# Keys of two attentions projected feature-major and stacked through DRAM

## The edit

In the first and third attention keys are no longer turned on TensorE. `project_keys` multiplies the weight's turned matrix (its rows put in another order on the host) with the context, so that features stand on the partitions and tokens run along; the third attention makes a second product with partner features for the rotation. The three bf16 parts of a whole batch (`k_part`) are stored to a DRAM tensor that was cleared at the start, with a row for every pair of feature and head, and are fetched back as the six terms of the stacked tile `KS`, which now has three buffers. This happens one pipeline step ahead of the turn of the queries. The two attentions' steps are written out instead of looped. The experts' weights are loaded in the second attention, and one part of the expert routing (`experts_of_blocks`, `share_of_sum`) comes later, with the comparisons of `at_place` made as one operation for eight tiles. In the diff `...` marks what is left out.

```diff
+SLOTS = 3
+K_TERMS = (0, 1, 2, 0, 1, 0)
+K_SPLITS = {"a0": 2, "a1": 4}
+STORES = 2
...
+        self.stacked = ctx
+        turned = not ctx
         seq = [("xT", "f", "act"), ("Q0", "w", "dve")] + ([] if ctx else [("cT", "f", "act")])
-        seq += [("m", "b", "dve"), ("K0", "w", "act"), ("qk", "f", "dve" if rope else "act"), ("o1", "d", "dve")]
+        seq += [("m", "b", "dve")] + ([("K0", "w", "act")] if turned else [])
+        seq += [("qk", "f", "dve" if rope else "act"), ("o1", "d", "dve")]
         seq += [(f"S{n}", "w", "dve") for n in range(half // 2)]
-        seq += [("Q1", "w", "dve"), ("K1", "w", "dve"), ("o2", "d", "act")]
+        seq += [("Q1", "w", "dve")] + ([("K1", "w", "dve")] if turned else []) + [("o2", "d", "act")]
         seq += [(f"S{n}", "w", "dve") for n in range(half // 2, half)]
         seq += [("o3", "d", "dve"), ("v", "w", "act")]
         seq += [(f"S{n}", "w", "dve") for n in range(half, 2 * half)]
+        seq += [] if turned else [("kk", "k", "dve")]
         self.seq = seq
...
+    if unrolled:
+        for b in range(-3, B + 1):
+            peeled(b)
+        return
...
 
         def first_context(sp, L, par):
-            sp.dma_start(xcT[par][:, S:2 * S], ctx_in[par]).then_inc(A[L.name][f"ctx{par}"], 16)
+            sp.dma_start(ctxT[par][:], ctx_in[par]).then_inc(context_in[par], 16)
+
+        def earlier(L):
+            return 0 if L.name == "a0" else B
+
+        def k_at(L, f, k):
+            return (2 * B if L.rope else 0) + K_SPLITS[L.name] * f.idx + k
+
+        def stack_keys(sp, L, f):
+
+            s = A[L.name]
+            base = 16 * STORES * PARTS * (earlier(L) + f.idx)
+            n = K_SPLITS[L.name]
+
+            def store(k):
+                if k == 0:
+                    sp.wait_ge(k_high, earlier(L) + f.idx + 1)
+                else:
+                    sp.wait_ge(k_split, k_at(L, f, n - 2 + k))
+                for j in range(2):
+                    lo = 2 * P * k + P * j
+                    sp.dma_start(k_parts[f.par][lo:lo + P].rearrange("(f h) t -> f h t", h=2)[:, j, :],
+                                 k_part[64 * j:64 * j + 64, k, :]).then_inc(k_out, 16)
+
+            def fetch(k):
+                for t in range(TERMS):
+                    if K_TERMS[t] == k:
+                        sp.dma_start(KS[L.slot(f)][16 * t:16 * t + 16], k_parts[f.par][2 * P * k:2 * P * (k + 1)].rearrange(
+                            "(r h) t -> r h t", h=H)).then_inc(keys_in[f.par], 16)
+
+            store(0)
+            if f.idx >= SLOTS:
+                sp.wait_ge(s["st"], f.of(8, -8 * (SLOTS - 1)))
+            for k in range(PARTS):
+                sp.wait_ge(k_out, base + 16 * STORES * (k + 1))
+                if k + 1 < PARTS:
+                    store(k + 1)
+                fetch(k)
...
+            sp.wait_ge(zeroed, 4)
+            for T in k_parts:
+                sp.dma_start(T.rearrange("(n p) t -> p n t", p=P), bcast(zero_row[:].bitcast(BF16), 1, T.shape[0] // P))\
+                    .then_inc(keys_zeroed, 16)
...
                 if L.name == "f0":
+                    load_experts(sp)
                     blocks_sp(sp)
                 else:
                     s = A[L.name]
-                    if n == 0:
-                        load_experts(sp)
-                    else:
+                    if n:
...
-                    with sp.Fori(0, B // 2 - 1) as r:
-                        for par in range(2):
-
-                            sp.wait_ge(s["w_ready"], Batch(r, par).of(L.fills("w"), L.filled("v")))
-                            sp.dma_start(xcT[par][:, S:2 * S], ctx_in[bass.ds(2 * r + (2 + par), 1)].rearrange(
-                                "b d t -> d (b t)")).then_inc(s[f"ctx{par}"], 16)
+                    if n == 0:
+                        sp.wait_ge(keys_zeroed, 2 * 16)
+                    for b in range(B):
+                        f = Batch(b // 2, b % 2)
+                        stack_keys(sp, L, f)
+                        if n == 0 and f.first():
+
+                            sp.wait_ge(ksel_set, 1)
+                            for T in KS[1:SLOTS]:
+                                sp.dma_start(T[MROW:P], KS[0][MROW:P]).then_inc(ksel_set, 16)
+                        if b + 2 < B:
+
+                            if b:
+                                sp.wait_ge(s["w_ready"], f.previous().of(L.fills("w"), L.filled("v")))
+                            sp.dma_start(ctxT[(b + 2) % SLOTS][:], ctx_in[b + 2]).then_inc(context_in[f.par], 16)
 
             queues_sp(sp)
...
+            def add_turned_keys(f):
+
+                pool.wait_ge(s["k_dve"], f.of(1, 1))
+                pool.tensor_tensor(k_s, k_s, k_t, ALU.add).then_inc(k_split, 1)
+
+            def split_keys(f):
+
+                n = K_SPLITS[L.name]
+                pool.wait_ge(k_high, earlier(L) + f.idx + 1)
+                if L.rope:
+                    pool.tensor_tensor(k_rest, k_s, k_part[:, 0], ALU.subtract).then_inc(k_split, 1)
+                    pool.wait_ge(k_split, k_at(L, f, 2))
+                else:
+                    pool.wait_ge(s["k_dve"], f.of(1, 1))
+                pool.tensor_copy(k_part[:, 1], k_rest).then_inc(k_split, 1)
+                pool.wait_ge(k_split, k_at(L, f, n - 1))
+                pool.tensor_tensor(k_part[:, 2], k_rest, k_part[:, 1], ALU.subtract).then_inc(k_split, 1)
+
...
+                if L.stacked:
+                    pool.wait_ge(s["high"], f.of(1, 1))
+                    pool.tensor_tensor(pairs(rest), pairs(qk_s), slots[:, :, 0, :], ALU.subtract).then_inc(s["split"], 1)
+                    return
...
+                    act.activation(slots[:, :, 0:3, :], bcast(pairs(qk_s), 2, 3), ACT.Copy).then_inc(s["high"], 1)
+                    return
                 q, k = view_qk(qk_s, 0, hd), view_qk(qk_s, 1, hd)
...
+            def high_keys(f):
+
+                if L.rope:
+                    act.wait_ge(k_split, k_at(L, f, 1))
+                    src = k_s
+                else:
+                    src = item(f, "kk")[:, 0:S]
+                if earlier(L) + f.idx:
+                    act.wait_ge(k_out, 16 * STORES * PARTS * (earlier(L) + f.idx))
+                act.activation(k_part[:, 0], src, ACT.Copy).then_inc(k_high, 1)
 
...
+            def keys(f):
+
+                bank = item(f, "kk")
+                if L.rope:
+                    if not f.first():
+                        dve.wait_ge(k_split, k_at(L, f, 0))
+                    for half_of, (to, col) in enumerate(((k_s, 0), (k_t, 1))):
+                        last = dve.scalar_tensor_tensor(to, bank[:, half_of * S:(half_of + 1) * S], bias_cols[:, col:col + 1],
+                                                        turn_t[:, half_of, :], ALU.add, ALU.mult)
+                    last.then_inc(s["k_dve"], 1)
+                    return
+                if not f.first():
+                    dve.wait_ge(k_split, k_at(L, f, 0))
+                dve.wait_ge(k_high, earlier(L) + f.idx + 1)
+                dve.tensor_tensor(k_rest, bank[:, 0:S], k_part[:, 0], ALU.subtract).then_inc(s["k_dve"], 1)
+
+            def rotate_queries(f):
+
+                tab = rope_t[:, 16:16 + 2 * TPB * hd].rearrange("p (c i d) -> p c i d", c=2, d=hd)
+                bank = item(f, "qk")[:, 0:S].rearrange("p (i h d) -> p i h d", i=TPB, d=hd)
+                over = lambda T, lo, hi: bcast(T[:, :, lo:hi], 2, H)
+                if not f.first():
+                    dve.wait_ge(s["split"], f.of(3, 0))
+                to_s, to_t = [T[:, 0].rearrange("p i (h d) -> p i h d", d=hd) for T in (qk_s, qk_t)]
+                dve.tensor_tensor(to_s, bank, over(tab[:, 0], 0, hd), ALU.mult).then_inc(s["rope"], 1)
+                for me, you in ((0, 4), (4, 0)):
+                    dve.tensor_tensor(to_t[:, :, :, me:me + 4], bank[:, :, :, you:you + 4], over(tab[:, 1], me, me + 4),
+                                      ALU.mult).then_inc(s["rope"], 1)
+                dve.wait_ge(s["rope"], f.of(3, 3))
+                dve.sem_inc(s["f_dve"], 1)
...
+                if b.known and b.turn == 0 and b.idx == 2:
+
+                    experts_of_blocks(dve, then)
+                    dve.sem_inc(placed, 1)
+                    share_of_sum(dve, then)
...
             for c, to in enumerate(at_place):
-                for t in range(8):
-                    last = dve.tensor_scalar(to[:, t, :], place_b[:], place_f[:, 8 * c + t:8 * c + t + 1], None, ALU.is_equal)
-                last.then_inc(at_places, 1)
-            if n == 0:
-                experts_of_blocks(dve, then)
-                share_of_sum(dve, then)
+                dve.tensor_tensor(to, place_f[:, 8 * c:8 * c + 8].unsqueeze(2).broadcast_to([P, 8, P]),
+                                  place_b[:].unsqueeze(1).broadcast_to([P, 8, P]), ALU.is_equal).then_inc(at_places, 1)
...
+            def project_keys(at):
+                g = at.g
+                bank = claim("kk", at)
```

(100 more changed lines are left out.)

111 lines of the change are left out of this document (66 added, 45 removed).

## The computation

```python
def attention(q_in, ctx, Wq, Wk, Wv, Wo):        # 16 heads
    qh = (q_in @ Wq.T).reshape(8, 256, 16, hd).transpose(0, 2, 1, 3)
    kh = (ctx @ Wk.T).reshape(8, 256, 16, hd).transpose(0, 2, 1, 3)
    vh = (ctx @ Wv.T).reshape(8, 256, 16, hd).transpose(0, 2, 1, 3)
    probs = softmax(mask(qh @ kh.T / sqrt(hd)))
    return (probs @ vh).transpose(0, 2, 1, 3).reshape(8, 256, -1) @ Wo.T

# x (8, 256, 128), ctx_1024 (8, 256, 128), float32
# 1: hd 8, strictly causal, biases on v and output
x = x + L0_xattn(layernorm(x), ctx_1024, ctx_1024)
# 2: RMS norm, causal self-attention of width 64 (hd 4, rotary), then eight
#    experts of inner width 256, the best two per token
x = x + L0_ffn(layernorm(x))
# 3: hd 8, no mask, rotary (rotate_half) on q and k, biases on q, k, v, output
x = x + L1_xattn(layernorm(x), ctx_1024, ctx_1024)
# 4: eight experts of inner width 512, the best two per token, queues of 640
x = x + L1_ffn(layernorm(x))
```

## Baseline

| what | value |
|---|---|
| time, median of 3 runs | 915.27 us (913.24 to 916.07) |
| the profiled execution's own time | 916.48 us |
| its span in the trace | 914.8 us |
| granted TensorE clock, mean of the span | 0.869 of full speed |
| TensorE matmul busy | 659.3 us (72%) |
| VectorE busy | 537.0 us (59%) |
| GpSimd busy | 394.0 us (43%) |
| ScalarE busy | 385.1 us (42%) |
| chain that ended last, by engine | TensorE 47%, VectorE 22%, issue 11%, GpSimd 7%, DMA 6%, ScalarE 5% |
| one step of the first attention, from the same piece of the chain | 80.28 to 99.13 us |
| one step of the third attention, from the same matmul | 605.61 to 627.53 us |

### Profiler output for the unedited kernel

One profiled execution on the slowest core, in us unless ns is written; L12 is line 12 of the kernel. 1 busy time (PEld: TensorE's weight loads), 2 busy tenths in 40 slices (PEclk: granted clock), 3 DMA queues, 4 the chain that ended last, 5 costly groups with the idle time before them and its releaser, 6 DMA issues.

```text
span 914.8 us, 17622 instructions
## 1 busy us (share of the span) xinstructions
PE 659.3 (72%) x5777; PEld 454.0 (50%) x5778; DVE 537.0 (59%) x1425; ACT 385.1 (42%) x656; POOL 394.0 (43%) x598
## 2 busy tenths in 40 slices
PE   1699998836988888535777804888898876199970
PEld 1566766614656665332444403455565545067650
DVE  4878777626788775673333343888888735701113
ACT  1276666522665666213333302456556541033320
POOL 2355564433455443515777613232222001367772
PEclk9999999966899999657999955699999985589995
DMA  7600000000000000101111260000000001021115
GB/s 242 211 8 8 12 6 2 1 1 0 1 2 1 0 2 2 35 12 32 49 47 47 34 188 8 7 6 8 6 6 6 2 1 47 15 47 44 46 46 150
DMA packets 33249, 31.74 MB, mean 35 GB/s; under 512 B 4663, under 2 KB 27530, under 8 KB 33188
## 3 DMA queue, kind: packets, MB, share of 16 engines
q1 hardware_dynamic: 28068, 21.48, 8.0%
q0 software_dynamic: 5120, 9.46, 4.2%
HBM read 21.48 MB, written 10.49 MB: 35 GB/s over the span
## 4 chain that ended last, share of the span: by engine, by line
PE 47%; DVE 22%; issue 11%; POOL 7%; DMA 6%; ACT 5%; SPq 1%; POOLq 0%; DVEq 0%; ACTq 0%
DVE row_max L1015 6%; PE OT L1531 6%; PE W L1477 5%; PE ST L1755 3%; PE W L1459 3%; PE ST L1508 3%; PE ST L1711 3%; ACT PT L790 3%; PE W L1425 2%; PE W L1480 2%; PE OT L1766 2%; POOL PT L584 2%; PE W L1766 2%; DMA PT<-token_rows,in_from 1%; PE W L1566 1%
## 5 line engine op out<-in xcount | busy, mean ns | idle before, releaser
L1015 DVE TENSOR_REDUCE row_max<-W 128x4 f32<-128x512 f32 (+1 forms) x320 | 204.9, 684 | 63.0 <-PE W L1480 43.9
L1477 PE MATMUL W<-KS,QS 96*128 96x256 bf16 (+1 forms) x768 | 134.2, 269 | 26.4 <-DVE KS L1007 7.4
L790 ACT ACTIVATE PT<-ST,exp_shift 128x768 f32<-128x768 f32 x128 | 109.8, 898 | 35.3 <-PE ST L1510 35.1
L1477 PEld LDWEIGHTS W<-KS,QS 96*128 96x128 bf16 x768 | 72.7, 102 | 68.2 <-issue 14.0
L1531 PE MATMUL OT<-PT,VA 128*32 128x256 f32 (+1 forms) x1536 | 89.2, 350 | 14.5 <-POOL PT L581 7.2
L1508 PE MATMUL ST<-QS,KS 128*128 128x256 bf16 x384 | 84.6, 280 | 3.5 <-DVE QS L1034 2.3
L1480 PE MATMUL W<-const_b 128*128 128x128 bf16 x512 | 85.2, 228 | 0.0
L543 POOL TENSOR_TENSOR qk_s<-qk_s,qk_t 128x256 f32<-128x256 f32 (+1 forms) x16 | 15.9, 994 | 140.0 <-DVE qk_t L980 140.0
L790 ACT ACTIVATE PT<-ST 128x1024 f32<-128x1024 f32 x64 | 62.8, 1021 | 26.8 <-PE ST L1512 26.7
L1459 PE MATMUL W<-const_b,parts 128*96 128x128 bf16 x640 | 58.2, 241 | 13.4 <-POOL parts L569 9.2
L1531 PEld LDWEIGHTS OT<-PT,VA 128*32 128x32 f32 x1536 | 40.4, 109 | 50.9 <-POOL PT L581 11.9
(11 more groups left out here) (218 smaller groups left out, 1378.9 us busy)
## 6 DMA issues: line engine op xcount, KB each, us to landing
w_sb<-block_out SPq DMA_DIRECT2D x16, 256.0 KB, 4.4
xcT<-in_ctx SPq DMA_DIRECT2D x16, 128.0 KB, 2.3
w_sb<-in_L_ffn_w SPq DMA_DIRECT2D x2, 1024.0 KB, 6.9
cf_sb<-in_L_ffn_c_fc SPq DMA_DIRECT2D x1, 2048.0 KB, 14.9
token_rows<-tokens SPq DMA_DIRECT2D x8, 256.0 KB, 2.3
block_out<-zero_row SPq DMA_DIRECT2D x1, 2048.0 KB, 9.0
out<-X SPq DMA_DIRECT2D x4, 256.0 KB, 2.3
const_f<-const_c SPq DMA_DIRECT2D x1, 720.5 KB, 7.8
```

The lines of the kernel that those rows point to most:

```text
L790: act.activation(PT[p % 4][:, :, 0:L.cols], ST[p % 2][:, :, 0:L.cols], ACT.Exp, bias=exp_shift[:] if L.causal else 0.0, scale=L.scale).the ...
L1015: dve.tensor_reduce(row_max[:, i, h:h + k], bank[:, 0:k * t].rearrange("p (h t) -> p h t", t=t), AX.X, ALU.max).then_inc(s["w_dve"], 1)
L1477: last = pe.matmul(bank[:, j * t:(j + 1) * t], QS[m.par][0:MROW, h // L.per_group, i * P:(i + 1) * P], KS[m.par][0:MROW, h, 0:t], start=Tr ...
```

## Expected

No single engine was full: waits pass between TensorE, the busiest, VectorE's row maxima, ScalarE and, in the first attention, GpSimd's last split. 17 + 12 + 3 + 1 - 2 = 31 us saved, so 884 us, range 868 to 904.

## Timing with the edit

Faster: a run takes 1.7% less time than it did.

The changed kernel took 900.62 us (median of 4 runs, 897.97 to 902.89) against 915.67 us before (913.24 to 917.35, 4 runs): a ratio of 0.983, 95% interval 0.9802 to 0.9857. That is 15 us, where 31 us had been forecast. Two of the four runs show a mean granted clock of 0.872 to 0.876 and took 898 to 899 us; the other two, one of them the profiled one, show 0.863 to 0.864 and took 902 to 903 us.

A forecast was written before the change was run, and what follows sets the result against it.

The forecast's parts named there:

- I count 2.1 us a step, 17 us over eight: First attention: fewer transposes, projections and splits, no masked key copies or loop register waits, partly overlapping, save 2.1 us a step.
- come early in the step, where GpSimd waits anyhow: First attention: the key's own splits fall early in the step, in time GpSimd spends waiting; no size given.
- 1.5 us a step, 12 us over eight: Third attention: VectorE nets 1.5 us less; TensorE loses 16 transposes but gains a second projection for rotated keys.
- The round trip takes some 10 us and hides behind a step: Both attentions: twelve transfers per step through DRAM, perhaps 10 us, start a step ahead and show only when each fills.
- gains nothing or loses 2 us: Third attention's start: keys cannot start before the context lands, 8.86 us behind a zero fill; gain nothing or 2 us lost.
- Three us at the first start: First attention's filling: the old start also waited for key transposes and copies; 3 us gained.
- 1 to 2 us in the routing: Expert routing: taking expert bookkeeping off the routing chain gives 1 to 2 us.
- The strongest way to the slower side: Splits, stores and fetches outlast a step; row scores wait some 2 us net in 16 steps, near 945 us; slower 0.08.

## Review

### Why the forecast was twice too large

**The main cause.** A gain of 31 us was forecast, and 15 us were measured. The change took work out of the first attention and put a new handoff into the one place that sets its step. Each step ends with the last product of weights and values, and the next begins with the copy of the turned queries on VectorE, from which a fixed run of VectorE work (query copies, maxima, statistics, output normalisation) takes 4.06 us to the first row maximum, before and after. The new kernel projects the next keys just behind those last values, hands them to ScalarE and VectorE, and VectorE may copy no query until it has subtracted. In addition the keys shared a PSUM bank with the next step's turned tokens, so TensorE idled 1.0 us meanwhile. From the last values to the first row maximum a step took 6.0 us before and 8.1 us after; the rest of the step fell only from 12.84 to 12.27 us. A step went from 18.85-19.13 to 20.17-20.41 us. Some 0.6 us of that is TensorE's clock, which was lower behind the seam in this profile: with the third attention's key bank moved and the first attention unaltered, the clock stayed full, the same seam took 7.5 us and a step 19.77 us. Moving the first attention's key bank alone made a step 18.70 us and the kernel 895.7 us; projecting the keys ahead of the last values, without that bank, made it 18.04 us and the kernel 889.6 us. The 15 us that were gained came from elsewhere: between output copies, 8.2 us from the third attention and 8.1 us from the stretch between the second and the third. Of these 8.1 us, 2.2 are the experts' routing and 3.2 the third attention's start; the other 2.7 us, in the experts' work between them, were in no term of the forecast, and no run separates them. The measured 900.62 us lay inside the forecast's range of 868 to 904 us only because these parts made up for some of what the first attention did not bring.

Point by point:

- *"I count 2.1 us a step, 17 us over eight" for the first attention: this step failed.* Its terms were durations of removed work, 1.25 us of transposes, 0.3 us of projections, 0.65 us of a split. Of the transposes the 8 in the middle of the step were on the chain: 0.57 us came back there (12.84 to 12.27 us). The GpSimd split at the seam did go, and the key projection took its place with 0.64 us, followed by 0.39 us on ScalarE and 0.43 us on VectorE with their handoffs. Even with the keys off the seam a step gained 0.8 us (18.85 to 18.04), not 2.1: the fixed run on VectorE starts only 0.2 us sooner, 1.71 us after the last values instead of 1.95, because TensorE's own values and transposes (0.86, 0.37 and 0.46 us) now fill that time. Where no keys are left to project, in the last stretch but one of the first attention, the changed kernel took 17.14 us from last values to last values instead of 18.53: there, without the handoff, 1.4 us did come back.
- *The key's own splits "come early in the step, where GpSimd waits anyhow": true of GpSimd and beside the point.* GpSimd is free there: it waits 2.0 us a step for VectorE's subtraction. But the first piece of that splitting is on ScalarE and VectorE, at the head of the orders of both, and VectorE, which waits 1.0 us for ScalarE's piece, has its fixed run behind it.
- *1.5 us a step, 12 us over eight, in the third attention: right in kind.* A step fell by 1.3 us on average (21.77 to 20.46 us), and the seven intervals gave 8.2 us. That the size came so near the forecast is partly luck. Here too the keys' bank held back the queries' transposes: with another bank a step was 19.63 us, 2.1 us less than before the change, so 0.8 us lost at the bank offset a saving larger than counted. No run separates VectorE's part of that saving from TensorE's.
- *The round trip takes some 10 us and hides behind a step: right, though it takes longer.* At the third attention's start, where it shows, it ran from the first store at 552.32 us to the first row score at 565.83 us, 13.5 us; in the middle of either attention a step of some 20 us hides it. SyncE's row of the first pair of stores, the high part:

```profile
552.32 1.15 SPq L475 DMA_DIRECT2D k_parts<-k_part  x2
```

  The chain of waits of the changed kernel there, in which the stores of the middle part come first (before, the context's transfer had taken 8.86 us):

```profile
539.13 8.88 DMA ctxT<-in_ctx
...
555.46 0.45 SPq L475
...
558.69 4.22 DMA k_parts<-k_part
562.93 2.85 DMA KS<-k_parts
565.83 0.62 PE W L1669 x2
```

  The Trainium skill, "DMA: Bandwidth & Descriptors", section "Anatomy of one DMA — SWDGE (gpsimd) path", lays most of the roughly 2 us of fixed cost of a transfer issued by GpSimd to the confirmation that the last byte has landed. Here SyncE issues, and the median store of 32 KB landed 1.9 us after its issue, near that total; no run shows what the 1.9 us consist of. The 13.5 us are three such rounds of stores and fetches, six of each, with GpSimd's splits between them.
- *The third attention's start "gains nothing or loses 2 us": wrong the other way.* Row scores began at 565.83 us instead of 567.26, and from the context's landing to the first output copy it took 53.5 us (548.05 to 601.55) instead of 56.7 us (549.62 to 606.36).
- *Three us at the first start, 1 to 2 us in the routing: 3.2 us and 2.2 us, near the forecast.* The first step's last values began at 57.96 us instead of 61.20. Its output copy came only 1.3 us sooner, as the keys' handoff already stands between the two. The routing is counted from the second attention's last output copy to the first gather (369.65 to 415.59 us before, 372.95 to 416.68 after). The first start depends on the later load of the experts' weights: with that load put back at the start the first output copy came 21.8 us later, and the kernel took 922.8 us, longer than before the change. The forecast had not priced this part, without which the rest would have been a loss.
- *The strongest way to the slower side, the round trip outlasting a step: it did not happen.* Row scores in the middle of either attention wait for query copies and output normalisation, not for a fetch.

The second attention, whose steps the change does not touch, lost 2.0 us in this profile, and that goes with TensorE's clock. One of its steps took 20.27 us at a granted clock of 0.92, where before the change it took 18.91 us at 1.00; up to its first output copy TensorE was busy 39.65 us in 307 matmuls at 0.63, before 37.76 us in as many at 0.68. In the run with only the third attention's key bank moved it took 181.46 us, less than the 182.39 us before the change, so it is not a lasting cost. What lowered the clock there stays open.

### What to carry to other kernels

Price a removed instruction by the seam it stands in, not by its duration: find the handoff that starts the engine with the longest fixed run, and ask what the change puts in front of it. When a pipeline gains a stage, look at which buffer it takes in the rotation and who takes that buffer next, and at its place in each engine's fixed order: a small item at the head of an in-order queue delays all that stands behind it. A product for a later step belongs where its engine waits anyhow.

### What the runs showed of the hardware that was not expected

- A short pause can come with a cost beyond its own length. In the changed kernel's profile TensorE idled for 1.0 us at the seam, and the granted clock, 1.00 just before, was 0.61 and 0.53 in the two stretches behind it (mostly the lower level, 1.2 GHz) and 1.00 again after them; a step took 20.17 to 20.41 us. Four stretches of the changed kernel's profile, by time, with the duration, the busy time of TensorE, weight loads, VectorE, ScalarE and GpSimd (and count), the granted clock, DMA share and GB/s:

```profile
99.00:101.00 2.00, 1.28 (x18) 0.56 (x10) 0.93 (x5) 0.38 (x1) 0.39 (x1) 1.00 0.00 0
101.00:103.00 2.00, 1.68 (x13) 1.67 (x14) 0.44 (x2) 0.87 (x2) 1.07 (x2) 0.61 0.16 33
103.00:105.00 2.00, 1.93 (x11) 1.45 (x12) 1.94 (x4) 0.43 (x2) 0.00 (x0) 0.53 0.10 21
105.00:107.00 2.00, 1.69 (x25) 1.49 (x23) 1.76 (x9) 2.00 (x3) 0.95 (x2) 1.00 0.30 86
```

  In the run with only the third attention's key bank moved, the same instructions with the same 1.0 us of idle time kept 2.4 GHz, and a step took 19.77 us. So a pause of this length is sometimes followed by a lower clock and sometimes not; why is not shown.
- Small stores behind large loads wait in the queue as well as in the issuing order: with the experts' weights loaded first, the first four key stores took 14.95 us instead of 4.03 us, after SyncE had come to them 10.9 us later (26.77 instead of 15.87 us). Meanwhile, from 20 to 38 us, the core's DMA engines moved 373 GB/s on the mean, in the changed kernel 134.
